# Copying gather indices one step ahead instead of two in a graph-network kernel

### What does this kernel compute?

```python
agg = segment_sum(x[src], dst, num_segments=6250)      # x: 6250 x 256
h = relu(agg @ W_rel + b_rel + x @ W_root)             # 512 wide
i, f, g, o = split(h @ W_ih.T + b_ih + b_hh, 4)
h_lstm = sigmoid(o) * tanh(sigmoid(i) * tanh(g))
out = layernorm(x + h_lstm @ W_fc + b_fc)              # 256 wide
```

### What does the change do?

The constant that says how many steps ahead of its gather an index column is copied goes from 2 to 1. Everything else follows from it. Before the loop, one step's columns are copied instead of two. Within a step, the copies between the gathers are those of the next step instead of the one after. The wait on `gathered` is for `s + 2` instead of `s + 3`. The wait on `idx_copied` keeps its value, `s * QC + QC`.

```diff
 RING = 7
-IDX_AHEAD = 2
+IDX_AHEAD = 1
 HOTS = 4
```

### Where does the old version spend its time?

How to read it: one execution, slowest core, us unless ns; L and a number is a source line. 1 busy time by engine, 2 the same in 40 slices (tenths; PEclk the granted TensorE clock), 3 DMA queues, 4 the chain that set the end, 5 groups by cost and what they waited for, 6 DMA issues and landing times.

```text
span 2099.7 us, 32537 instructions
## 1 busy us (share of the span) xinstructions
PE 1531.6 (73%) x6531; PEld 1199.2 (57%) x6532; DVE 778.4 (37%) x1635; ACT 390.2 (19%) x720; POOL 1339.2 (64%) x2098
## 2 busy tenths in 40 slices
PE   0044657467887868776767997888786999978888
PEld 0022345244665657565555786766564878866776
DVE  8554625344521213343434221244344322322232
ACT  0000011021200112222122121322221222322223
POOL 4855686647575757566857766548566657667760
PEclk9965667676887889888888998988897999998989
DMA  7844464535465746445645765436445656555550
GB/s 267 314 120 117 116 193 130 145 102 163 129 207 152 214 144 180 121 142 144 180 135 167 219 197 177 140 92 174 117 140 146 184 184 205 158 161 164 164 152 16
DMA packets 132285, 334.45 MB, mean 159 GB/s; under 512 B 18527, under 2 KB 63228, under 8 KB 130534
## 3 DMA queue, kind: packets, MB, share of 16 engines
q0 software_dynamic: 81984, 267.98, 44.2%
q10 hardware_dynamic: 46248, 48.38, 7.4%
q1 hardware_dynamic: 3936, 16.62, 2.1%
HBM read 313.70 MB, written 19.20 MB: 159 GB/s over the span
## 4 chain that ended last, share of the span: by engine, by line
PE 48%; issue 17%; DVEq 14%; another core or an unknown queue 9%; DVE 8%; POOL 2%; DMA 1%; ACT 1%; POOLq 0%; ACTq 0%; SPq 0%
PE ps_blk L516 18%; PE ps_agg L455 10%; PE ps_win L443 7%; DVEq L872 4%; PE ps_y L524 4%; PE ps_blk L498 3%; PE ps_blk L503 3%; DVEq L862 2%; DVEq L867 2%; DVE hot_key L877 2%; PE ps_tr L430 2%; POOL rows L367 1%; DVEq L886 1%; DVE hot_lo L874 1%
## 5 line engine op out<-in xcount | busy, mean ns | idle before, releaser
L382 POOL DMA_INDIRECT rows<-x_parts,idx x1008 | 1025.7, 1018 | 662.2 <-PE ps_agg L455 493.6
L516 PE MATMUL ps_blk<-cell,wih_sb 128*128 128x250 f32 x2400 | 549.4, 386 | 24.8 <-issue 14.0
L516 PEld LDWEIGHTS ps_blk<-cell,wih_sb 128*128 128x128 f32 x2400 | 463.6, 196 | 97.0 <-issue 25.3
L455 PE MATMUL ps_agg<-rows,onehot 128*125 x1204 | 371.3, 465 | 157.3 <-DVE onehot L886 112.7
L455 PEld LDWEIGHTS ps_agg<-rows,onehot 128*125 128x125 f32 x1204 | 258.3, 219 | 239.4 <-issue 180.7
L886 DVE SCALAR_TENSOR_TENSOR onehot<-iota_f,tile_first,dst_u 128x500 f32 x301 | 223.3, 744 | 340.1 <-remote 151.8
L643 ACT ACTIVATE cell<-ps_blk,bg_sb 128x250 f32<-128x250 f32 x300 | 138.4, 471 | 754.3 <-remote 355.5
L352 POOL COPY idx<-src_sb 128x1 int32 x1044 | 264.3, 254 | 15.4 <-issue 8.8
L443 PE MATMUL ps_win<-adj,hot_key 128*128 128x250 f32 x588 | 161.6, 418 | 47.6 <-issue 43.4
L430 PE MATMUL ps_tr<-hot_key,hot_lo 128*128 x344 | 80.6, 360 | 147.5 <-issue 77.6
L872 DVE TENSOR_SCALAR rel<-key,span_key x213 | 51.7, 243 | 350.7 <-issue 238.8
(11 more groups left out here) (120 smaller groups left out, 801.7 us busy)
## 6 DMA issues: line engine op xcount, KB each, us to landing
hot_key<-in_xb ACTq DMA_DIRECT2D x21, 896.0 KB
rows<-x_parts,idx POOLq DMA_INDIRECT x1008
x_t<-in_xT ACTq DMA_DIRECT2D x25, 250.0 KB
x_n<-in_x ACTq DMA_DIRECT2D x25, 250.0 KB
out<-y ACTq DMA_DIRECT2D x25, 250.0 KB
x_parts<-wih_sb SPq DMA_DIRECT2D x4, 1024.0 KB, 6.5
wih_sb<-in_x ACTq DMA_DIRECT2D x6, 512.0 KB, 7.9
x_parts<-cell SPq DMA_DIRECT2D x2, 1024.0 KB, 7.1
```

Of the source, the lines that this page charges most:

```text
L382: g.indirect_dma_start(rows_f[:, k * QC + j, :], None, x_parts, bass.IndirectOffsetOnAxis(ap=idx[:, k, j:j + 1], axis=0)).then_inc(landed[ ...
L455: ins = mm(o, onehot[:, hot * QC + j, 0:TN], rows[:, ds(slot + j, 1), :].squeeze(1), start=(first and j == 0), stop=False)
L516: last = mm(o, wih_sb[:, k, col:col + P], h_t[:, k, :], start=(k == 0), stop=(k == KH - 1))
```

### How long did it take before?

| | |
|---|---|
| median of 3 runs | 2127.27 us |
| lowest and highest | 2091.54, 2128.14 us |
| the profiled execution's own time | 2101.71 us |
| its span in the profile | 2099.7 us |
| mean granted TensorE clock | 0.846 |
| PE busy | 1531.6 us (73%) |
| POOL busy | 1339.2 us (64%) |
| DVE busy | 778.4 us (37%) |
| 1008 gathers of the loop, on POOL | 1025.7 us, 1018 ns each |
| 1044 index copies, on POOL | 264.3 us, 254 ns each |
| 1204 matmuls of gathered rows, on PE | 371.3 us, 465 ns each |
| chain that ended last | PE 48%, issue 17%, DVEq 14%, POOL 2% |

### What was expected?

The prediction took TensorE to bound the kernel, with about 120 us more of POOL coming out of its 493.6 us of idle time. Some 0 to 3 us on the path that sets the end gave 2120 us, range 2088 to 2150 us.

### Faster or slower?

The kernel now needs 10.2% less time.

| | before | after |
|---|---|---|
| median | 2095.02 us (10 runs, 2079.06 to 2128.14) | 1876.31 us (10 runs, 1874.26 to 1883.78) |
| ratio after/before | | 0.898, 95% interval 0.895 to 0.901 |
| profiled execution: time, span | 2101.71, 2099.7 us | 1877.3, 1875.3 us |
| PE busy | 1531.6 us (73%) | 1482.6 us (79%) |
| POOL busy | 1339.2 us (64%) | 1361.9 us (73%) |

A forecast was written before the change was run, and what follows sets the result against it.

The forecast's parts named there:

- removes nothing from the loop: In the loop: each step keeps four gathers and four copies, one gather every 1.32 us, about 5.3 us a step.
- the path that sets the end: Whole kernel: border and head costs that reach the end time sum to some 0 to 3 us.
- What bounds the kernel where the change acts is TensorE, not the gathers.: In the loop: PE waited 2.5 us for landed gathers, POOL idled 493.6 us for PE to free ring slots.
- The cost of a border: At each loop border POOL waits for a step's last copy: 0.05 to 1.1 us, estimated 0.5 us, 120 us in all.
- The rival with a border of 2 us: Loop: sequencer address work stands in the open, 2 us a border, about 2190 us; chance 0.09 for slower by over 2%.
- The level: Whole kernel: 2120 us, beside runs before of 2091.54 to 2128.14 us; chance 0.87 for within 2%.
- The head: Before the loop: four copies fewer before the first gather, against six new borders, about zero.

### Why was the prediction wrong?

The forecast was 2120 us, no measurable change; the kernel took 1876.31 us. The step that failed is that the change "removes nothing from the loop", so that the path that sets the end had a term for the cost of a slower POOL (0 to 3 us) and none for what POOL's pace did to the other engines.

The main cause: while POOL issued gathers at 5.3 us a step of four (one in 1.33 us), the sequencers of PE and DVE were held, for some 273 us of the run, to about one let-go in 0.71 us, for instructions whose medians are 32 to 72 ns in PE's loop. With the change POOL's sequencer stops at each border between two steps until the last index copy is done; that lengthens the step to 6.0 us, and with it the holding is gone: 277 register, branch and assert instructions of PE's and DVE's sequencers took 0.6 to 0.8 us before, none after. While they were held (from 111 to 1300 us), PE was busy 42% of the time, against 79% otherwise. That it is the length of the step, and not the stop, the distance or the queue, is shown by a kernel that keeps the lead of two steps, has no stop and only clears an unused tile once a step (5.8 us): 1847.77 us, a ratio of 0.891. The same kernel with the clear cut to one element (5.33 us a step) had a ratio of 1.005, and with 256 elements (5.58 us) 0.921. With the copies taken out, so that gathers came every 1.25 us, the kernel took 2234.85 us, 1.061 of the time before.

Point by point:

- "What bounds the kernel where the change acts is TensorE, not the gathers." Half right, and it is the ground of the failed step. Gathers did not bound it: PE waited for one only 2.5 us. But TensorE did not bound it either. From 111 to 1300 us PE was busy 848.08 of 1189 us, so 29% idle, and the forecast did not ask what stood behind that idle time. It was in the trace, as "issue" (waits of PE in the kernel before):

```profile
PE ps_tr L430 <- issue: 77.6, 52, 9.0
...
PE ps_win L430 <- issue: 59.2, 42, 7.5
PE ps_win L443 <- issue: 43.4, 50, 2.1
PE ps_agg L455 <- issue: 41.8, 24, 5.9
...
PE ps_blk L498 <- issue: 20.3, 5, 15.3
```

  In the kernel after, the same view:

```profile
PE ps_tr L430 <- issue: 58.9, 57, 1.5
...
PE ps_agg L455 <- issue: 24.4, 19, 3.4
...
PE ps_win L430 <- issue: 9.5, 16, 1.2
```

  The five rows sum to 242 us before; after, the three that are left come to 93 us, and the longest single wait fell from 15.3 to 3.4 us. "issue" says that the profile shows no late semaphore, which leaves the sequencer itself. Four kinds of loop instruction with medians of 32 to 72 ns don't make up 9 or 15 us; waits of that length under this name were the sign. A held DVE shows, too: PE's waits for DVE's one-hot matrices of the window sums (hot_key) fell from 103.6 to 45.1 us.
- The cost of a border, estimated at 0.5 us between a floor of 0.05 and a ceiling of 1.1, 120 us in all: measured 0.72 us (0.87 against 0.15) at 208 borders, so 150 us. The loop has 252 steps (1008 gathers), not 245, which changes little. The size is about right, and POOL's idle time shrank as forecast: its wait for PE fell from 493.6 to 83.2 us.
- "On the path that sets the end the sum is some 0 to 3 us": wrong on its own side, too, since not all of the cost was hidden. PE's wait for landed gathers rose from 2.5 to 108.6 us, which the larger gain outweighed. The span fell by 224.4 us; PE's idle time by 175.4 (568.1 to 392.7) and its busy time by 49.0, where the mean granted clock rose from 0.846 to 0.884 and a matmul of the dense product (L443) took 374 instead of 418 ns. That the clock rose because the holding ended is likely but not tested apart: over the eleven kernels it was 0.884 to 0.898 with at most 132 held instructions, 0.860 with 171 and 0.827 to 0.850 with 217 and more.
- The rival with a border of 2 us and about 2190 us did not happen: a border cost 0.72 us.
- The level: 2120 us leaned on three runs before with a median of 2127.27 us; with ten runs it was 2095.02 us. This is small beside the miss.
- The head: POOL's last gather of the first seven steps began at 102.43 instead of 100.40 us, and the first of the loop at 113.19 instead of 111.55 us. So 1.6 us lost, where "about zero" was said.

What was ruled out: the bytes moved (rows of half the size at the old pace gave 0.991); the number of gathers and copies queued ahead (cut from four pairs to one at each border, with no loss of pace: 1.002); the distance between copy and gather (two steps, with the stop: 0.903, as with the change); the copies themselves (taken out, 1.061). The Trainium skill, Runtime: NRT & Kernel Launch, section Instruction fetch mechanics, gives another way in which sequencers stall: a taken branch to code that is not held must wait for a fetch of it by DMA. The traces speak against it here: the instruction queues moved 63 and 54 packets (1.03 and 0.44 MB) before and 64 and 54 (1.05 and 0.44 MB) after, and the instructions held were register operations and moves as well as branches.

What stays open is the mechanism below that: what the issue of a gather shares with PE's and DVE's sequencers, why they are let go every 0.71 us, and why it takes 4 to 63 us of unbroken work of POOL to begin. The length of a step may not be all of it either: with a stop at one border of seven the ratio was 0.975 (0.953 to 0.996) and the held time 173 us instead of 273, probably because most long stretches end when POOL pauses and take a while to come back. That the holding makes the kernel longer rests on both moving together over eleven kernels and on PE's lower share of work while it lasts; the sum of 224 us isn't split up further. It wasn't tried whether the same happens with nothing recorded: every run here has a recorded span and clock, so a part of the recording in it is not excluded.

### What carries over to other kernels?

An engine that is "off the critical path" can slow the others without any semaphore between them. Where POOL issues indirect DMAs back to back, look at the minimum, median and maximum of plain register and branch instructions on the other engines' sequencers, and at idle time put down to "issue": if instructions of 30 ns now and then take 0.7 us, try gathers at a slower pace that the consumer can still bear. Here a step of 5.8 us was slow enough, and a small clear on POOL was as good a brake as the stop that the change makes (ratio 0.891 against 0.898, with intervals that overlap). Where the limit lies in another kernel, nothing here shows.

### What I had not expected of the hardware

- Register, move and branch instructions on PE's and DVE's sequencers (in PE's loop with medians of 32 to 72 ns) stretched to 0.71 us, at the same moments on both, while POOL's were not touched (its register instructions for the copies had a maximum of 194 ns before).
- The limit is sharp: with a clear of 1, 256 and 544 elements a step took 5.33, 5.58 and 5.81 us, and the kernel gained nothing, 8% and 11%.
- Taking 1008 copies off POOL made the kernel 6% slower, though its gathers then read other rows, and adding 252 clears that nobody reads made it 11% faster.
